# One layer's slot attention: turned queries and keys, and another order on four engines

## The chip, the cores and the metric

One core of a Trainium2 chip runs the whole program. The metric is the device time of one execution in microseconds. The core has five engines that work side by side, each with its own queue of instructions that it takes strictly in order: TensorE (PE, matrix products and transposes), VectorE (DVE), ScalarE (ACT), GpSimd (POOL) and SyncE (SP, which issues the DMAs). They meet only through semaphores. An engine that waits holds up everything behind the wait in its own queue.

## The reference, cut to what matters

A decoder layer over x of 32 sequences x 128 positions x 128 features: slot attention, then cross attention with 16 heads and a bias, then a feed-forward part with experts. The change touches the first part alone:

```python
q = swish(x @ Wq); k = swish(x @ Wk); v = x @ Wv       # x normalised; 4 heads of 32
f = log_sigmoid(x @ Wf) / 8;  s = 1 - exp(f)           # 64 slots a head
# per position t, per head:
hk = hk * exp(f_t) + k_t (x) s_t;  p = softmax((q_t / sqrt(32)) . hk)
hv = hv * exp(f_t) + s_t (x) v_t;  o_t = p . hv
o = o * rsqrt(mean(o * o) + 1e-5);  x = x + o @ Wo
```

The recurrence over t is computed in parallel: with E = exp(cumulative sum of f), the logits are E times a causal product of (q k^T) with s/E, and the outputs a causal product of (p E)(s/E)^T with v. The softmax is left unnormalised: its sum of exponentials rs goes into the last root as a floor, rsqrt(mean(o^2) + eps rs^2).

## The kernel before, in words

The program runs three stages, one after the other with a short overlap: slot attention over 16 pairs of sequences, cross attention over 32 sequences, and the experts over 8 groups of four. The change is in the first.

Slot attention is a software pipeline of ticks t = 0 to 19. In tick t each engine works at five ages: *gate* on pair t (normalised x turned, projected, its log-sigmoid), *turn* on pair t-1 (decay sums, swish, slots), *intra* on pair t-2 (attention, logits, softmax), *mix* on pair t-3 (outputs), *finish* on pair t-4 (projection, added to the stream). The order of the calls at the end of gsa_tensor, gsa_scalar, gsa_vector and gsa_pool is the order of the queues, written by hand. Ticks 6 to 13 are a loop; the others are written out, with the setup of the weights between ticks 0, 1, 2 and 3, and the first three steps of cross attention between ticks 16, 17, 18 and 19. Cross attention's step 0 begins only when the last pair is added to the stream (G["x1"]).

Within a tick of the kernel before, TensorE runs: attention scores (L431), slot_mix (L463), outputs turned (L481), decay_sums (L394), x turned (L379), slot_logits (L440), queries and keys turned (L411), the projection of queries, keys and gates (L386, called z here; one product of 512 columns for each of the two sequences), outputs (L473), slots turned (L421), values (L400), softmax weights turned (L451), output projection (L489). ScalarE computes the log-sigmoid of z in three passes over 1024 columns: |z| (L537), exp (L541), ln (L545); VectorE joins them to the log-sigmoid LS (L656). Then follow the sigmoid (L551, an exp of LS), the decays (L557), exp and exp(-) of the decay sums (L565, L566), and copies out of PSUM of what TensorE turned: x (L531), queries and keys (L578), slots (L584), values (L572), softmax weights (L594), outputs (L600, L606). ScalarE also takes the softmax's exp (L588) and the normalisation (L522). VectorE has the swish (L664), the masks (L680, L707), logits and maxima (L687, L693, L696), slots (L672), sums (L701, L717), the floor (L715, L720), the last product (L726) and the addition to the stream (L733). GpSimd spreads the queries over heads (L782), multiplies softmax weights by E (L800), squares the outputs (L788) and takes the root (L794). The setup's last products on TensorE are L278 to L283. In cross attention's steps, L1126 and L1131 are GpSimd's, L1036 is VectorE's normalisation that waits for GpSimd's root (L1119), and L871 is the first product of scores.

Of the kernel before, what the change touches and what calls it, by code (L numbers as in the profile page):

```python
# [25 lines left out]
EPS = 1e-5  # L26
# [24 lines left out]
def decoder(nc, x, ctx_in, fside, amask, kmask, g_wq, g_wk, g_wv, g_wf, g_norm, g_wo,  # L51
# [6 lines left out]
    with stack:  # L58
# [29 lines left out]
        minus_one = sb("minus_one", [128, 16])  # L88

# [215 lines left out]
        def setup_vector(dve):  # L305
# [42 lines left out]
        rr = carve([128, 2 * GH])  # L348
        on = carve([128, 2 * GH, GK])
# [4 lines left out]
        sg = carve([128, 2, 256])  # L354
        dec = carve([128, 2, 256])
        qk = carve([128, 2, 256])
# [3 lines left out]
            "silu", "qkTp", "qkT", "qbd", "csum", "eminus", "s", "sTp", "sT", "a", "am", "l", "vp", "v",  # L360
            "lgts", "mx", "shift", "p", "sum", "pp", "ppTp", "ppT", "b", "bm", "o", "un", "sq", "ss", "rt", "rt2", "r",
# [11 lines left out]
        def gsa_tensor(pe, t, par, gate, turn, intra, mix, finish, ahead):  # L373
            def x_turned():
                need(pe, G["xn"], t + 1)
                need(pe, G["sT"], t - 1)
                need(pe, G["onT"], t - 3)
# [4 lines left out]
            def queries_keys_gates():  # L382
                need(pe, G["xT"], t + 1)
                need(pe, G["silu"], t)
                for b in range(2):
                    last = nc.tensor.matmul(bank(b), xT[:, par, b, :], g_wqkf[:], start=True, stop=True)  # L386
                last.then_inc(G["z"], 1)

            def decay_sums():
# [4 lines left out]
                nc.tensor.matmul(bank(3), tri_centred[:], LS[:, :, 256:512], start=True, stop=True).then_inc(G["csum"], 1)  # L394
# [49 lines left out]
            def weights_turned():  # L444
                p = t - 2
# [31 lines left out]
            def outputs_turned():  # L477
                need(pe, G["on"], t - 3)
                need(pe, G["sT"], upto(t - 1, PAIRS))
                for b in range(2):  # L480
# [1247 lines left out]
```

## Time and profile before

| | us |
|---|---|
| median of three runs | 650.83 (649.04 to 657.33) |
| the profiled execution, its time | 655.97 |
| the profiled execution, its span | 654.2 |
| slot attention, first projection z of a pair | 9.24 |
| z of pair 3 | 56.49 |
| z of pair 15 | 199.01 |
| first scores of cross attention's step 0 (L871) | 255.66 |

The span runs from the first to the last instruction; the execution's own time is a little longer. Busy shares over the whole span are PE 83%, DVE 78%, ACT 67%, POOL 56%, but the three stages have different limits, so they say little of slot attention. In a row of a timeline the first number is the start, the second the length. TensorE's instructions overlap in their pipeline, and so do neighbours on ScalarE and VectorE, so the time that an instruction takes of its queue is the distance of its start to the next start. Products in float32 show as two records of a matmul each, transposes as one.

### The profile page before, as it was taken

Reading aid. Unit: us, or ns where it says so; the run is one execution under the profiler, and the core shown is the slowest. Engines: PE = TensorE matmul, PEld = TensorE weight load, DVE = VectorE, ACT = ScalarE, POOL = GpSimd, SP = SyncE. Lnnn points to the kernel's source line nnn. Section 1 sums busy time; section 2 is a strip of 40 time slices with the busy share of each in tenths; the row PEclk is TensorE's granted clock in tenths of the full one; section 3 lists DMA queues with packets and bytes.
Section 4 is the critical chain, followed back from the end, with each engine's and each line's share of the span. In section 5 each row is a group of like instructions: output and inputs, shape, how many; then the busy total and the mean of one; then the engine's idle time right before and its main releaser. Section 6 shows DMA issues by size and latency. Waiting matters only on the chain. (4 is left out here: it accounts for less than half of the span.)

```text
span 654.2 us, 16036 instructions
## 1 busy us (share of the span) xinstructions
PE 540.1 (83%) x4272; PEld 404.2 (62%) x4272; DVE 509.6 (78%) x2036; ACT 439.2 (67%) x1569; POOL 365.9 (56%) x365
## 2 busy tenths in 40 slices
PE   2589999999999765778878878877776799999986
PEld 1357777777778643555555555555544677878864
DVE  1446878878888625999999999999987688888872
ACT  3655787787786214999999999999996133333321
POOL 5123454453543457888888888888860344444430
PEclk9778999999999755999999999999997599999999
DMA  5930000000000033888888887788810000000000
GB/s 129 212 54 1 2 0 2 0 0 0 0 1 1 1 69 73 139 140 148 150 149 148 148 139 136 141 153 148 149 21 2 0 18 3 25 20 19 18 17 16
DMA packets 87510, 42.37 MB, mean 65 GB/s; under 512 B 7466, under 2 KB 87220, under 8 KB 87476
## 3 DMA queue, kind: packets, MB, share of 16 engines
q1 hardware_dynamic: 87476, 41.97, 35.2%
q8 instruction: 16, 0.26, 0.2%
q14 instruction: 18, 0.15, 0.1%
HBM read 39.86 MB, written 2.10 MB: 64 GB/s over the span
## 5 line engine op out<-in xcount | busy, mean ns | idle before, releaser
L957 ACT ACTIVATE c_P<-c_P,c_min 128x128 f32<-128x128 f32 x512 | 221.0, 636 | 0.0
L957 ACT ACTIVATION_READ_ACCUMULATOR c_P<-c_P,c_min 128x1 f32 x512 | 184.4, 435 | 0.0
L1126 POOL TENSOR_TENSOR c_bias<-c_fside,c_cm 128x2048 f32<-128x2048 f32 x32 | 145.5, 4546 | 3.0 <-DVE c_cm L1043 3.0
L1018 DVE CUSTOM_DVE_ANT_0 c_P<-banks,c_bias 128x128 f32<-128x128 f32 x512 | 117.4, 288 | 7.3 <-issue 4.1
L913 PE MATMUL banks<-ident,c_P 128*128 128x128 f32 x512 | 84.3, 289 | 28.1 <-ACT c_P L957 25.2
L913 PEld LDWEIGHTS banks<-ident,c_P 128*128 128x128 f32 x512 | 57.4, 145 | 47.2 <-ACT c_P L957 30.4
L1053 DVE COPY shared<-banks 128x512 f32<-128x512 f32 x96 | 66.1, 689 | 3.1 <-PE banks L913 3.1
L1468 POOL TENSOR_TENSOR xs<-shared,xs 128x512 fp32r<-128x512 f32 x8 | 10.8, 1352 | 89.3 <-ACT xs L1300 89.3
L1233 PE MATMUL banks<-um,lb_s 128*128 128x512 f32 x192 | 57.5, 416 | 2.7 <-ACT shared L1290 1.9
L1290 ACT ACTIVATE shared<-banks,bi_col 128x512 f32<-128x512 f32 x32 | 22.0, 688 | 41.1 <-PE banks L1233 41.1
L766 POOL TENSOR_TENSOR lower<-meanvar,minus_one 128x2 f32<-128x2 f32 x16 | 3.1, 197 | 80.3 <-DVE meanvar L647 80.1
L1233 PEld LDWEIGHTS banks<-um,lb_s 128*128 128x128 f32 x192 | 35.4, 194 | 19.3 <-ACT shared L1290 12.5
L1018 DVE DVE_READ_ACCUMULATOR2_ANT c_min<- 128x1 f32 x512 | 43.8, 86 | 0.0
L871 PE MATMUL banks<-shared,c_q 32*128 32x512 f32 x256 | 38.4, 670 | 1.3 <-DVE X L733 0.5
L473 PEld LDWEIGHTS banks<-shared 128*128 128x128 f32 x256 | 32.5, 200 | 7.1 <-issue 6.2
L924 PE MATMUL banks<-shared,c_vpad 128*32 128x128 f32 x1024 | 36.3, 285 | 0.6 <-ACT shared L978 0.6
L1295 ACT COPY shared<-banks 128x512 f32<-128x512 f32 x8 | 4.7, 587 | 44.6 <-PE banks L1207 44.6
L1131 POOL TENSOR_TENSOR shared<-c_k,k_mask 128x512 f32<-128x512 f32 x32 | 33.5, 1046 | 1.1 <-ACT c_k L973 1.1
L1257 PE MATMUL banks<-woT,shared 128*128 128x128 f32 x256 | 30.7, 278 | 3.2 <-DVE shared L1419 3.1
L1419 DVE SCALAR_TENSOR_TENSOR shared<-banks,neg_bi,shared 128x512 f32<-128x512 f32 x32 | 23.4, 748 | 12.6 <-PE banks L1233 12.3
L386 PE MATMUL banks<-g_wqkf,shared 128*128 128x512 f32 x64 | 32.6, 634 | 0.5 <-ACT shared L531 0.5
L800 POOL TENSOR_TENSOR shared<-shared 128x512 f32<-128x512 f32 x16 | 20.4, 1274 | 22.4 <-ACT shared L588 22.4
(195 smaller groups left out, 1444.3 us busy)
## 6 DMA issues: line engine op xcount, KB each, us to landing
c_fside<-in_fside_Bx16xSxS_dram SPq DMA_DIRECT2D x64, 512.0 KB, 7.2
X<-in_x_dram SPq DMA_DIRECT2D x4, 512.0 KB, 4.9
c_ctx<-in_ctx_dram SPq DMA_DIRECT2D x32, 64.0 KB, 5.2
out_dram<-shared SPq DMA_DIRECT2D x8, 256.0 KB, 2.3
kmask_sb<-in_mask_BxS_bf_dram SPq DMA_DIRECT2D x1, 512.0 KB, 7.0
c_P<-in_L_ffn_wi_dram SPq DMA_DIRECT2D x1, 256.0 KB
c_P<-in_L_ffn_wo_dram SPq DMA_DIRECT2D x1, 256.0 KB
c_P<-in_L_ffn_lora_B_dram SPq DMA_DIRECT2D x4, 64.0 KB
```

What stands on the lines that cost most here:

```text
L386: last = nc.tensor.matmul(bank(b), xT[:, par, b, :], g_wqkf[:], start=True, stop=True)
L473: last = nc.tensor.matmul(bank(6)[:, 128 * b + GK * h:128 * b + GK * h + GK], Bm[:, 4 * (h % 2) + 2 * b + h // 2, :], vS[:, q, b, GK * h:G ...
L871: nc.tensor.matmul(bank(SCORE_BANKS[i]), qx[rows, o, :], kbd[rows, o, :, :].rearrange("p j s -> p (j s)"), start=True, stop=True).then_inc ...
L913: last = nc.tensor.transpose(bank(2 + i % 2)[:, 128 * j:128 * j + 128], P[:, q, XG * i + j, :], ident[:])
L924: last = nc.tensor.matmul(bank(7)[32 * i:32 * i + 32, 0:128], vp[:, o, VPAD * i + 32 * j:VPAD * i + 32 * j + 32], PTs[:, o, i, 128 * j:128 ...
L957: last = nc.scalar.activation(P[:, par, h, :], P[:, par, h, :], ACT.Exp, bias=mn[:, par, h:h + 1], scale=-1.0, accum_out=rsx[:, par, h:h + 1])
L1018: last = nc.vector.tensor_tensor_reduce(out=P[:, o, h, :], in0=bank(SCORE_BANKS[i])[:, 128 * j:128 * j + 128], in1=fm[:, o, h, :], scale=- ...
L1053: nc.vector.tensor_copy(PTs[:, q, i, :], bank(2 + i % 2)).then_inc(C["ptD"], 1)
L1126: nc.gpsimd.tensor_tensor(fm[:, q, :, :], fs[:, q, :, :], bc(cm[:], XH), ALU.add).then_inc(C["fm"], 1)
L1131: nc.gpsimd.tensor_tensor(kbd[:, q, :, :], bc(kx[:], XG), inner(k_mask[:], 128), ALU.mult).then_inc(C["kbd"], 1)
L1233: last = nc.tensor.matmul(out, weight[:, a, :], moving[:, b, :], start=start and k == 0, stop=stop and k == len(PASSES) - 1, **also)
L1257: last = nc.tensor.matmul(bank(7)[:, 128 * b:128 * b + 128], hT[:, c, 128 * b:128 * b + 128], woT[:, c, :], start=(c == 0), stop=(c == FC ...
```

## The change

- Queries and keys come out of the projection already turned: for these, the weights are the standing operand and both sequences stream through at once (two products of 256 columns); the gates keep the old form (two of 256). The result fills bank 0 (queries and keys) and bank 1 (gates). The transposes L411, the copy L578 and their buffer qk are gone; the swish writes qkT itself.
- On ScalarE the three passes of the logarithm stand in one row, and the softmax's exp, the copies of outputs, slots and values come behind them.
- The softmax weights are turned in mix of the next tick instead of at the end of intra, on TensorE and on ScalarE; slot_mix comes behind decay_sums, and the turned outputs behind slot_logits.
- On VectorE the slots come ahead of the logits, the log-sigmoid ahead of the softmax sums. The floor (now two products and an addition) and the last product on the outputs are on GpSimd, in mix, one tick earlier than VectorE had the last product.

```diff
@@ tensors
+        slot_eps = sb("slot_eps", [128, 16])
...
-            fill(pool, (minus_half, -0.5), (minus_one, -1.0), (eps_tile, EPS), (ident, 0.0))
+            fill(pool, (minus_half, -0.5), (minus_one, -1.0), (slot_eps, GK * EPS), (eps_tile, EPS), (ident, 0.0))
...
+        ss2 = carve([128, 2 * GH])
...
-        sg = carve([128, 2, 256])
+        sg = carve([128, 512])
         dec = carve([128, 2, 256])
-        qk = carve([128, 2, 256])
@@ gsa_tensor
             def x_turned():
-                need(pe, G["onT"], t - 3)
+                need(pe, G["onT"], t - 4)
...
             def queries_keys_gates():
+                both = xT[:, par, :, :].rearrange("p b t -> p (b t)")
+                for w in range(2):
+                    nc.tensor.matmul(bank(0)[:, 256 * w:256 * w + 256], g_wqkf[:, 128 * w:128 * w + 128], both, start=True, stop=True)
                 for b in range(2):
-                    last = nc.tensor.matmul(bank(b), xT[:, par, b, :], g_wqkf[:], start=True, stop=True)
+                    last = nc.tensor.matmul(bank(1)[:, 256 * b:256 * b + 256], xT[:, par, b, :], g_wqkf[:, 256:512],
+                                            start=True, stop=True)
...
-            def qk_turned():
-                p = t - 1
-                need(pe, G["silu"], p + 1)
-                need(pe, G["xT"], upto(t + 1, PAIRS))
-                need(pe, G["onT"], t - 3)
-                for w in range(2):
-                    for b in range(2):
-                        i = 2 * w + b
-                        last = nc.tensor.transpose(bank(2)[:, 128 * i:128 * i + 128], qk[:, b, 128 * w:128 * w + 128], ident[:])
-                last.then_inc(G["qkTp"], 1)
...
             def s_turned():
-                need(pe, G["qkT"], p + 1)
+                need(pe, G["xT"], upto(t + 1, PAIRS))
+                need(pe, G["onT"], t - 3)
...
             def weights_turned():
-                p = t - 2
+                p = t - 3
...
             if mix:
-                slot_mix()
-            if finish:
-                outputs_turned()
+                weights_turned()
             if turn:
                 decay_sums()
+            if mix:
+                slot_mix()
             if gate:
                 x_turned()
             if intra:
                 slot_logits()
-            if turn:
-                qk_turned()
+            if finish:
+                outputs_turned()
...
-            if intra:
-                weights_turned()
@@ gsa_scalar
-            def qk_turned():
...
             def weights_turned():
-                p, q = t - 2, par
+                p, q = t - 3, 1 - par
...
             if turn:
                 sigmoids()
+            if mix:
+                weights_turned()
+            if turn:
+                decays()
+                decay_exps()
+            if gate:
+                x_turned()
             if finish:
                 outputs_turned()
             if gate:
-                x_turned()
-            if turn:
-                decays()
-                decay_exps()
-                qk_turned()
-            if gate:
                 absolutes()
+                exps()
+                logs()
             if intra:
                 slot_exps()
-            if gate:
-                exps()
             if mix:
                 outputs()
             if turn:
                 s_turned()
                 values()
-            if gate:
-                logs()
-            if intra:
-                weights_turned()
@@ gsa_vector
             def silu():
-                need(dve, G["qkTp"], p)
-                nc.vector.tensor_tensor(qk[:], banks[:, 0:2, 0:256], sg[:], ALU.mult).then_inc(G["silu"], 1)
+                need(dve, G["a"], p - 1)
+                nc.vector.tensor_tensor(qkT[:, q, :, :, :].rearrange("p w b t -> p (w b t)"), bank(0), sg[:],
+                                        ALU.mult).then_inc(G["silu"], 1)
...
             def mean_squares():
-                nc.vector.scalar_tensor_tensor(rt[:], rs[:, q, :], GK * EPS, rs[:, q, :], ALU.mult, ALU.mult).then_inc(G["rt"], 1)
                 need(dve, G["sq"], p + 1)
+                need(dve, G["rt2"], p)
                 nc.vector.tensor_reduce(ss[:], sq[:].rearrange("p (h v) -> p h v", v=GK), AX.X, ALU.add).then_inc(G["ss"], 1)
-                nc.vector.tensor_tensor(rt[:], rt[:], ss[:], ALU.add).then_inc(G["rt2"], 1)
-
-            def outputs_normalised():
...
             if ahead:
                 statistics()
+            if turn:
+                slots()
             if intra:
                 slot_logits()
                 slot_maxima()
-            if turn:
-                slots()
+            if gate:
+                log_sigmoid()
             if intra:
                 slot_sums()
+            if finish:
+                add_to_stream()
             if mix:
                 mean_squares()
-            if finish:
-                add_to_stream()
-            if gate:
-                log_sigmoid()
@@ gsa_pool
+            def floors():
+                p, q = t - 3, 1 - par
+                need(pool, G["sum"], p + 1)
+                need(pool, G["rt2"], p)
+                nc.gpsimd.tensor_tensor(rt[:], rs[:, q, :], rs[:, q, :], ALU.mult).then_inc(G["rt"], 1)
+                need(pool, G["rt"], p + 1)
+                nc.gpsimd.tensor_tensor(rt[:], rt[:], slot_eps[:, 0:2 * GH], ALU.mult).then_inc(G["rt1"], 1)
+
             def root():
                 p = t - 3
+                need(pool, G["ss"], p + 1)
+                need(pool, G["rt1"], p + 1)
+                need(pool, G["r"], p)
+                nc.gpsimd.tensor_tensor(ss2[:], rt[:], ss[:], ALU.add).then_inc(G["rt2"], 1)
                 need(pool, G["rt2"], p + 1)
                 need(pool, G["on"], p)
-                nc.gpsimd.tensor_tensor(rr[:], rt[:], minus_half[:, 0:2 * GH], ALU.pow).then_inc(G["r"], 1)
+                nc.gpsimd.tensor_tensor(rr[:], ss2[:], minus_half[:, 0:2 * GH], ALU.pow).then_inc(G["r"], 1)
+
+            def outputs_normalised():
+                p, q = t - 3, 1 - par
+                need(pool, G["r"], p + 1)
+                need(pool, G["onTp"], p)
+                nc.gpsimd.tensor_tensor(on[:], un[:, q, :].rearrange("p (h v) -> p h v", v=GK), inner(rr[:], GK),
+                                        ALU.mult).then_inc(G["on"], 1)
...
             if mix:
                 squares()
+                floors()
                 root()
+                outputs_normalised()
```

What follows is read from the programs' instruction lists. The tensors of this stage are carved out of one tile and all print as "shared"; "banks" is PSUM.

One tick of TensorE in the loop before, from the attention scores on:

```order
L431 MATMUL banks<-shared 128x256 x4
L463 MATMUL banks<-shared 128x128 x8
L481 MATMUL banks<-ident,shared 128x128 x2
L394 MATMUL banks<-shared,tri_centred 128x512
L379 MATMUL banks<-ident,shared 128x128 x2
L440 MATMUL banks<-shared 128x64 x8
L411 MATMUL banks<-ident,shared 128x128 x4
L386 MATMUL banks<-g_wqkf,shared 128x512 x2
L473 MATMUL banks<-shared 128x32 x8
L421 MATMUL banks<-ident,shared 128x128 x4
L400 MATMUL banks<-g_wv_sb,shared 128x128 x2
L451 MATMUL banks<-ident,shared 128x128 x4
```

The same tick now:

```order
L426 MATMUL banks<-shared 128x256 x4
L446 MATMUL banks<-ident,shared 128x128 x4
L399 MATMUL banks<-shared,tri_centred 128x512
L458 MATMUL banks<-shared 128x128 x8
L380 MATMUL banks<-ident,shared 128x128 x2
L435 MATMUL banks<-shared 128x64 x8
L477 MATMUL banks<-ident,shared 128x128 x2
L388 MATMUL banks<-shared,g_wqkf 128x256 x2
L390 MATMUL banks<-g_wqkf,shared 128x256 x2
L468 MATMUL banks<-shared 128x32 x8
L416 MATMUL banks<-ident,shared 128x128 x4
L405 MATMUL banks<-g_wv_sb,shared 128x128 x2
```

The turned queries and keys (L411) are gone, z is four products of 256 columns, the turned weights (was L451, now L446) stand behind the attention scores, ahead of slot_mix (was L463, now L458).

One tick of ScalarE before, from |z| on:

```order
L537 ACTIVATE shared<-banks 128x1024
L588 ACTIVATE shared<-shared 128x512
L541 ACTIVATE shared<-shared 128x1024
L600 COPY shared<-banks 128x256
L584 COPY shared<-banks 128x512
L572 COPY shared<-banks 128x256
L545 ACTIVATE shared<-shared 128x1024
L594 COPY shared<-banks 128x512
L522 ACTIVATE shared<-X,neg_mean,rstd 128x128 x2
L551 ACTIVATE shared<-shared 128x512
```

And now, from |z| to the copy of the turned weights:

```order
L531 ACTIVATE shared<-banks 128x1024
L535 ACTIVATE shared<-shared 128x1024
L539 ACTIVATE shared<-shared 128x1024
L576 ACTIVATE shared<-shared 128x512
L588 COPY shared<-banks 128x256
L572 COPY shared<-banks 128x512
L566 COPY shared<-banks 128x256
L516 ACTIVATE shared<-X,neg_mean,rstd 128x128 x2
L545 ACTIVATE shared<-shared 128x512
L582 COPY shared<-banks 128x512
```

The copy of the turned softmax weights (was L594, now L582) stood behind the logarithm and ahead of the normalisation; it now stands behind the whole row and the next pair's sigmoid (L545).

GpSimd at the end of the stage, from the squares of the last pair to cross attention's wide addition, before:

```order
L788 TENSOR_TENSOR shared<-shared 128x256
L794 TENSOR_TENSOR shared<-shared,minus_half 128x8
L1111 TENSOR_TENSOR X<-X,x_bias 128x128
L1126 TENSOR_TENSOR c_bias<-c_fside,c_cm 128x2048
L1131 TENSOR_TENSOR shared<-c_k,k_mask 128x512
L1116 TENSOR_TENSOR vareps<-meanvar,eps_tile 128x1
L1119 TENSOR_TENSOR rstd<-vareps,minus_half 128x1
```

And now:

```order
L760 TENSOR_TENSOR shared<-shared 128x256
L766 TENSOR_TENSOR shared<-shared 128x8
L768 TENSOR_TENSOR shared<-shared,slot_eps 128x8
L775 TENSOR_TENSOR shared<-shared 128x8
L778 TENSOR_TENSOR shared<-shared,minus_half 128x8
L784 TENSOR_TENSOR shared<-shared 128x256
L1104 TENSOR_TENSOR X<-X,x_bias 128x128
L1119 TENSOR_TENSOR c_bias<-c_fside,c_cm 128x2048
```

The last product (L784) stands ahead of cross attention's addition (was L1126, now L1119).

## Rows read from the trace of the kernel before

**Rows 1.** Stretches: us, busy PE, PEld, DVE, ACT, POOL, granted clock, DMA, GB/s
```profile
72.00:192.00 120.00, 114.19 (x868) 90.91 (x866) 100.17 (x182) 93.00 (x173) 58.54 (x82) 1.00 0.00 1
214.00:216.00 2.00, 1.87 (x10) 1.58 (x9) 1.22 (x3) 1.08 (x3) 1.26 (x3) 0.51 0.00 0
270.00:330.00 60.00, 47.79 (x531) 32.40 (x531) 56.30 (x344) 60.00 (x301) 52.54 (x40) 1.00 0.86 147
```

**Rows 2.** Timeline, TensorE, one tick of the loop: start, length, what
```profile
103.99 1.88 PE L386 MATMUL banks<-g_wqkf,shared 128*128 128x512 f32 x4
105.71 1.87 PE L473 MATMUL banks<-shared 128*128 128x32 f32 x16
...
107.88 0.61 PE L400 MATMUL banks<-g_wv_sb,shared 128*128 128x128 f32 x4
108.86 0.66 PE L451 MATMUL banks<-ident,shared 128*128 128x128 f32 x4 [0.36 <-POOL shared L800]
...
111.15 1.06 PE L463 MATMUL banks<-shared 64*128 64x128 f32 x16
112.35 0.44 PE L481 MATMUL banks<-ident,shared 128*128 128x128 f32 x2
112.62 1.02 PE L394 MATMUL banks<-shared,tri_centred 128*128 128x512 f32 x2
113.48 0.38 PE L379 MATMUL banks<-ident,shared 128*128 128x128 f32 x2
113.70 1.90 PE L440 MATMUL banks<-shared 128*128 128x64 f32 x16
115.43 0.61 PE L411 MATMUL banks<-ident,shared 128*128 128x128 f32 x4
115.88 1.88 PE L386 MATMUL banks<-g_wqkf,shared 128*128 128x512 f32 x4
```

**Rows 3.** Timeline, ScalarE, tick 1
```profile
24.09 1.02 ACT L537 ACTIVATE shared<-banks 128x1024 f32<-128x1024 f32 x1 [1.64 <-PE banks L386]
25.14 1.06 ACT L541 ACTIVATE shared<-shared 128x1024 f32<-128x1024 f32 x1
26.11 0.57 ACT L584 COPY shared<-banks 128x512 f32<-128x512 f32 x1
26.57 0.38 ACT L572 COPY shared<-banks 128x256 f32<-128x256 f32 x1
26.84 1.07 ACT L545 ACTIVATE shared<-shared 128x1024 f32<-128x1024 f32 x1
27.80 0.87 ACT L522 ACTIVATE shared<-X,neg_mean,rstd 128x128 f32<-128x128 f32 x2
```

**Rows 4.** Timeline, ScalarE, the softmax's exp in the tick of Rows 2
```profile
106.83 0.62 ACT L588 ACTIVATE shared<-shared 128x512 f32<-128x512 f32 x1
```

**Rows 5.** Timeline, GpSimd, behind it
```profile
107.53 1.27 POOL L800 TENSOR_TENSOR shared<-shared 128x512 f32<-128x512 f32 x1 [0.95 <-ACT shared L588]
```

**Rows 6.** Timeline, TensorE, tick 2 and the start of tick 3
```profile
41.15 0.66 PE L421 MATMUL banks<-ident,shared 128*128 128x128 f32 x4 [0.68 <-DVE shared L672]
41.64 0.61 PE L400 MATMUL banks<-g_wv_sb,shared 128*128 128x128 f32 x4
43.46 1.12 PE L451 MATMUL banks<-ident,shared 128*128 128x128 f32 x4 [1.21 <-POOL shared L800]
...
48.97 2.08 PE L431 MATMUL banks<-shared 64*128 64x256 f32 x8 [0.52 <-ACT f_bias L303]
```

**Rows 7.** Timeline, VectorE, last pair and start of cross attention
```profile
252.03 0.35 DVE L1036 TENSOR_SCALAR c_xn<-X,meanvar,rstd 128x128 f32<-128x128 f32 x1 [3.29 <-POOL rstd L1119]
252.30 0.42 DVE L726 TENSOR_TENSOR shared<-shared 128x256 f32<-128x256 f32 x1
255.18 0.42 DVE L733 TENSOR_TENSOR X<-banks,X 128x256 f32<-128x256 f32 x1 [2.46 <-PE banks L489]
```

**Rows 8.** Timeline, GpSimd, squares of the last pair
```profile
242.34 0.61 POOL L788 TENSOR_TENSOR shared<-shared 128x256 f32<-128x256 f32 x1 [6.02 <-ACT shared L600]
```

More of the change, by code:

```diff
@@ L353, in decoder @@
         LS = carve([128, 2, 512])
-        sg = carve([128, 2, 256])
+        sg = carve([128, 512])
         dec = carve([128, 2, 256])
-        qk = carve([128, 2, 256])
         G = {n: sem("g_" + n) for n in (
             "stats", "aggr", "vareps", "rstd", "lower", "neg", "xn", "xTp", "xT", "z", "abs", "exp1", "ln", "ls", "sig", "dec",
-            "silu", "qkTp", "qkT", "qbd", "csum", "eminus", "s", "sTp", "sT", "a", "am", "l", "vp", "v",
-            "lgts", "mx", "shift", "p", "sum", "pp", "ppTp", "ppT", "b", "bm", "o", "un", "sq", "ss", "rt", "rt2", "r",
+            "silu", "qbd", "csum", "eminus", "s", "sTp", "sT", "a", "am", "l", "vp", "v",
+            "lgts", "mx", "shift", "p", "sum", "pp", "ppTp", "ppT", "b", "bm", "o", "un", "sq", "ss", "rt", "rt1", "rt2", "r",
             "on", "onTp", "onT", "y", "x1")}
@@ L393, in decay_sums @@
                 need(pe, G["v"], p)
-                nc.tensor.matmul(bank(3), tri_centred[:], LS[:, :, 256:512], start=True, stop=True).then_inc(G["csum"], 1)
+                nc.tensor.matmul(bank(3), tri_centred[:], LS[:, 1, :], start=True, stop=True).then_inc(G["csum"], 1)
             def values():
@@ L479, in outputs_turned @@
                 need(pe, G["sT"], upto(t - 1, PAIRS))
+                need(pe, G["xT"], upto(t + 1, PAIRS))
                 for b in range(2):
@@ L550, in sigmoids @@
                 need(act, G["silu"], p)
-                nc.scalar.activation(sg[:], LS[:, :, 0:256], ACT.Exp).then_inc(G["sig"], 1)
+                nc.scalar.activation(sg[:], LS[:, 0, :], ACT.Exp).then_inc(G["sig"], 1)
             def decays():
@@ L556, in decays @@
                 need(act, G["s"], p)
-                nc.scalar.activation(dec[:], LS[:, :, 256:512], ACT.Exp, scale=1.0 / GATE_DIV).then_inc(G["dec"], 1)
+                nc.scalar.activation(dec[:].rearrange("p b m -> p (b m)"), LS[:, 1, :], ACT.Exp, scale=1.0 / GATE_DIV).then_inc(G["dec"], 1)
             def decay_exps():
@@ L572, in values @@
                 nc.scalar.copy(vS[:, q, :, :], bank(3)[:, 0:256].rearrange("p (b v) -> p b v", b=2)).then_inc(G["v"], 1)
-            def qk_turned():
-                p, q = t - 1, 1 - par
-                need(act, G["qkTp"], p + 1)
-                need(act, G["a"], p - 1)
-                nc.scalar.copy(qkT[:, q, :, :, :].rearrange("p w b t -> p (w b t)"), bank(2)).then_inc(G["qkT"], 1)
             def s_turned():
@@ L660, in silu @@
             def silu():
-                p = t - 1
+                p, q = t - 1, 1 - par
                 need(dve, G["sig"], p + 1)
-                need(dve, G["qkTp"], p)
-                nc.vector.tensor_tensor(qk[:], banks[:, 0:2, 0:256], sg[:], ALU.mult).then_inc(G["silu"], 1)
+                need(dve, G["a"], p - 1)
+                nc.vector.tensor_tensor(qkT[:, q, :, :, :].rearrange("p w b t -> p (w b t)"), bank(0), sg[:],
+                                        ALU.mult).then_inc(G["silu"], 1)
             def slots():
@@ L710, in mean_squares @@
             def mean_squares():
-                p, q = t - 3, 1 - par
-                need(dve, G["r"], p)
-                need(dve, G["sum"], p + 1)
-                nc.vector.scalar_tensor_tensor(rt[:], rs[:, q, :], GK * EPS, rs[:, q, :], ALU.mult, ALU.mult).then_inc(G["rt"], 1)
+                p = t - 3
                 need(dve, G["sq"], p + 1)
+                need(dve, G["rt2"], p)
                 nc.vector.tensor_reduce(ss[:], sq[:].rearrange("p (h v) -> p h v", v=GK), AX.X, ALU.add).then_inc(G["ss"], 1)
-                need(dve, G["ss"], p + 1)
-                need(dve, G["rt"], p + 1)
-                nc.vector.tensor_tensor(rt[:], rt[:], ss[:], ALU.add).then_inc(G["rt2"], 1)
-            def outputs_normalised():
-                p, q = t - 4, par
-                need(dve, G["r"], p + 1)
-                need(dve, G["onTp"], p)
-                nc.vector.tensor_tensor(on[:], un[:, q, :].rearrange("p (h v) -> p h v", v=GK), inner(rr[:], GK),
-                                        ALU.mult).then_inc(G["on"], 1)
             def add_to_stream():
@@ L736, in statistics @@
                 gsa_stats(dve, t + 1)
-            if finish:
-                outputs_normalised()
             if intra:
@@ L777, in heads_apart @@
                 p, q = t - 1, 1 - par
-                need(pool, G["qkT"], p + 1)
+                need(pool, G["silu"], p + 1)
                 need(pool, G["a"], p - 1)
```

1 line of the change is left out of this document (removed).

## The prediction

> **What bounds the kernel now.** I read the stretches first, then one tick of the loop on each engine, and last the two ends of the stage, where the ticks are not regular. Over 120 us of the steady part of slot attention TensorE is busy for 114.19 us, at a granted clock of 1.00, and VectorE for 100.17, ScalarE for 93.00 and GpSimd for 58.54 [rows 1]. The change touches nothing behind this stage, so all of its worth must come from slot attention's length: from the first z at 9.24 us to cross attention's first scores at 255.66.
>
> One tick is 11.89 us (115.88 less 103.99), and the reader should see in [rows 2] that TensorE waits only once that the row names: 0.36 us ahead of the turned softmax weights (L451), for GpSimd. That small wait is the end of a cycle through four engines: z starts at 0 and ends at 1.88; |z| follows on ScalarE at 1.92, the softmax's exp at 2.84 [rows 4], GpSimd's product at 3.54 [rows 5], L451 at 4.87, and from there TensorE runs L451 to L411 without a gap to the next z at 11.89. So the kernel before is bound twice over: by TensorE's own work (11.89 less 0.36, and some handovers) and by this cycle. Taking work from TensorE is worth something only if the cycle gets shorter too.
>
> **The steady tick.** I lay out the new tick from z = 0 with durations of the old one. TensorE loses L411, 0.45 us (115.43 to 115.88, [rows 2]). The four products of 256 columns in place of two of 512 stream the same columns. Four records of 512 columns take 1.72 us, 0.43 each, and the four of L411 with 128 columns 0.11 each: the time goes by the columns (4 x 0.11 = 0.44), and next to nothing is left for a weight load that stands beside it. So z stays 1.72 long and ends at 1.88. The Trainium skill ("TensorE: Matmul & The Clock Gate", Part 3, The mechanism) says that a weight load overlaps running matmuls only when its row group differs; all rows are used here, and z has twice the loads now. By that rule the sum would be about 5 us higher; the rows speak for the other.
>
> Then the row of the logarithm. |z| starts at 1.92. The exp behind it needs its result, so it starts 1.05 later (24.09 to 25.14, [rows 3], where the same dependence stood in tick 1), ln 1.09 after that (1.06 and the same 0.03), and the softmax's exp 0.96 after ln (26.84 to 27.80). That puts the softmax's exp at 5.02 instead of 2.84. Behind it in ScalarE's queue: this exp 0.52 (0.62 [rows 4] less the 0.10 that neighbours overlap), copy of the outputs 0.27, turned slots 0.46, values 0.27, normalisation 0.77, next sigmoid 0.52, and then the copy of the turned softmax weights, 0.57 to its end (lengths of the same shapes in [rows 3]). Together 1.92 + 1.05 + 1.09 + 0.96 + 0.52 + 0.27 + 0.46 + 0.27 + 0.77 + 0.52 + 0.57 + 0.04 for the handover = 8.44. Only then may slot_mix start. From it TensorE needs slot_mix 1.13 (between its length of 1.06 and the 1.20 to the next start), x turned 0.22, slot_logits 1.73, outputs turned 0.27 [rows 2], and the next z starts at **11.79**.
>
> The other way round leads to nearly the same place: softmax's exp at 5.02, GpSimd 0.70 later, L451 1.33 behind its start (107.53 to 108.86, [rows 2, 5]) at 7.05, then 0.45, and decay_sums 0.86 (112.62 to 113.48): 8.36. "A step later" is thus only two places later in TensorE's queue, while the softmax's exp is 2.18 us later: TensorE stands idle for about 1.1 us ahead of the turned weights in each tick. The gain on TensorE goes back into waiting, because the new cycle (z, the row on ScalarE, copy, slot_mix, logits, z) is as long as the old one. The tick goes from 11.89 to 11.8. Twelve of them lie between z of pair 3 and z of pair 15: **-1.2 us**, with bounds of +0.5 (each copy 0.02 to 0.03 longer, slot_mix 1.20) and -2.5 (slot_mix 1.06 and no handovers).
>
> What lies off this cycle I cost at nothing: VectorE loses the floor and the last product (L726 0.42, [rows 7]) but has spare time between maxima (done at about 2.6) and the log-sigmoid (from 5.2). The masks behind the squares' sum would end at 9.3, and slot_logits wants them at 9.9: 0.6 of cover. GpSimd gets four small products and the last product, 0.61 like its other product of that size [rows 8]: its tail ends near 10.8, and the next tick's work on it starts near 11.9. The sigmoid, swish and slots of the next pair are ready before their users.
>
> **The start.** Ticks 1 to 3 are a chain of waits, not a full TensorE, so here the change pays. Tick 1: z comes 0.43 earlier for want of L411, less the copy of x that now stands behind the exps; and the copies of slots and values stood between exp and ln (25.14 to 26.84 instead of 1.09: 0.6). That moves tick 2 by -1.0. In tick 2 L411 goes (-0.45). So do the wait for the slots (0.68, L421), which VectorE now makes ahead of the logits, and the wait for the softmax weights: L451 starts 1.82 behind L400, which takes 0.51 itself (-1.3). L451 itself stood ahead of the setup's products on which tick 3 waits, and blocked them for 0.9 (1.12 long, at the lower clock) [rows 6]. This makes -4.4 at the start of tick 3, from 48.97 to about 44.6. Tick 3 then has L451 in it and no L411: +0.9 - 0.45. **-3.9 us**, with bounds of -6 (the setup's products also find a warmer clock) and -2 (half of it is lost to a lower one, or to weights that land later).
>
> **The end.** For the last pair L726 stood on VectorE behind L1036, which waits for GpSimd's root of cross attention; then came the turn, projection and the addition at 255.18 [rows 7]. Now GpSimd makes the product, TensorE can project before L1036 is through, and the addition comes right behind L1036: 2.9 earlier (255.18 less 252.30). Against it, the product stands ahead of cross attention's wide additions on GpSimd, twice on the way to this L1036, each time 0.61 plus a handover of 0.1: +1.5. **-1.3 us**, bounds -3 and +1.5 (the projection is late after all).
>
> **Sum.** -1.2 - 3.9 - 1.3 = -6.4 us against the profiled execution's 655.97: 649.6. The median of the three runs is 5.1 lower, 650.83, so the same difference gives 644.4. Cross attention and the experts follow as they were, 6.4 us earlier. The runs before spread over 8 us, and about 2% (13 us) is what a measurement of this kernel can tell from no change.
>
> **Rivals.**
> - *TensorE alone sets the tick.* If ScalarE's row did not hold slot_mix back, the tick would be 11.89 - 0.45 - 0.36 = 11.1, twelve times -0.8, and with both ends -14.7: 636.1, 2.3% faster. For it: TensorE is the busiest engine. Against it: queues are in order and the row's eleven terms are all measured. 0.10.
> - *The second set of weight loads shows.* Four more loads per tick at 0.11 (as for L411's records, [rows 2]) stand in z, on the cycle: +0.44 x 12 = +5.3, 649.7. This is the time that the Trainium skill's rule on row groups, above, would give. 0.05.
> - *TensorE's clock falls in the loop.* The new idle stretch of 1.1 us a tick could do what a wait did after 212 us: a granted clock of 0.51, the lower level of 1.2 GHz, from 214 to 216 us [rows 1]. L451 takes 1.12 there where it takes 0.66 at full clock (at 43.46 and at 108.86, [rows 2, 6]). The part of the cycle on TensorE, z with 1.9 and slot_mix to the turned outputs with 3.3, would double where a spell covers it, so a spell costs 1 to 5 us. It decides the sign from 1.6 us a tick on (13 + 6.4 over twelve ticks). With 2 us a tick the time is 644.4 + 24 = 668.4, 2.7% slower. Against it: in cross attention TensorE is busy for 47.79 of 60 us, less than the 92% to come, and the clock is 1.00 throughout [rows 1]. 0.06 for a spell in nearly every tick, 0.11 for some, which end between 646 and 656.
> - *The change does not do what it says*: the weights turned a step later still wait. That is my forecast.
>
> **How the numbers follow.** The forecast has 0.68: 644.4, its own range 640 to 649. Faster by over 2% is the first rival and a little of the forecast's edge, 0.11. Slower by over 2% is the clock, 0.06. The rest, 0.83, is within 2%. The range goes down to the first rival (636) and up over the weight loads and a few spells of the lower clock, with the runs' own scatter: 635.5 to 656.
>
> **What would show it.** z to z in the loop at 11.8 and not 11.1. A wait of about 1.1 us ahead of the turned weights, released by GpSimd's product, and a short one ahead of slot_mix, released by ScalarE's copy. |z|, exp and ln 1.05 and 1.09 apart. z of pair 3 at about 52.6 instead of 56.49. VectorE busy less, with a gap ahead of the log-sigmoid. The last addition of the stage right behind L1036's counterpart. A tick of 11.1, a z longer than 1.9, or a granted clock under 1.00 between 60 and 190 us would prove me wrong.

## The result, and the profile after

The changed kernel takes 692.23 us (median of ten runs) against 655.82 of the kernel before in the same runs: a ratio of 1.0605, interval 1.0559 to 1.0652 (of the means of the runs, without one run of the kernel before that took 2687 us). The forecast was 644.4 us and a difference within 2%. Its profiled execution has a span of 688.1 us instead of 654.2.

| stretch (profiled executions) | before | after | forecast | measured difference |
|---|---|---|---|---|
| up to z of pair 3 | 56.49 | 51.94 | -3.9 | -4.6 |
| z of pair 3 to z of pair 15, twelve ticks | 142.52 | 180.50 | -1.2 | +38.0 |
| z of pair 15 to cross attention's step 0 | 56.65 | 60.72 | -1.3 | +4.1 |
| the rest of the span | 398.5 | 394.9 | 0 | -3.6 |

The loss is in the loop. The rest of the span lies between 394.9 and 399.9 us in the ten traces of this case, whatever the edit, so its -3.6 can't be put down to the change. The stretches of the changed kernel (us, busy PE, PEld, DVE, ACT, POOL, granted clock, DMA, GB/s) answer to [rows 1]:

```profile
60.00:72.00 12.00, 9.70 (x80) 8.53 (x80) 8.62 (x16) 8.66 (x16) 6.92 (x13) 1.00 0.01 1
72.00:192.00 120.00, 102.19 (x680) 81.50 (x676) 69.33 (x118) 69.11 (x124) 53.45 (x93) 0.84 0.00 0
```

Every engine is busy for less of the same 120 us than before, and the granted clock is 0.84 where it was 1.00. One tick on TensorE (start, length, what) answers to [rows 2]:

```profile
109.52 1.03 PE L388 MATMUL banks<-shared,g_wqkf 128*128 128x256 f32 x4
110.38 1.03 PE L390 MATMUL banks<-g_wqkf,shared 128*128 128x256 f32 x4
111.25 1.87 PE L468 MATMUL banks<-shared 128*128 128x32 f32 x16
...
113.42 0.61 PE L405 MATMUL banks<-g_wv_sb,shared 128*128 128x128 f32 x4
116.33 1.20 PE L485 MATMUL banks<-g_wo_sb,shared 128*128 128x128 f32 x4 [2.30 <-ACT shared L566]
117.46 2.08 PE L426 MATMUL banks<-shared 64*128 64x256 f32 x8
119.47 0.75 PE L446 MATMUL banks<-ident,shared 128*128 128x128 f32 x4
120.06 1.02 PE L399 MATMUL banks<-shared,tri_centred 128*128 128x512 f32 x2
121.01 1.16 PE L458 MATMUL banks<-shared 64*128 64x128 f32 x16
...
124.34 1.03 PE L388 MATMUL banks<-shared,g_wqkf 128*128 128x256 f32 x4
```

The reader should see the L485 row, the output projection. TensorE has done the values (L405) and then stands for 2.30 us until ScalarE's L566 has run. Ahead of the turned weights (L446), where the forecast had its 1.1 us, there is no wait at all. And what follows the wait is slow: the attention scores (L426) take 2.08 us, where the same shape took 1.13 in the kernel before. In the tick shown the lower clock has ended before the decay sums (L399, 1.02 us); in the next it still covers them (1.82 us at 135.19), and so the ticks alternate between 14.8 and 15.9 us. The same tick on ScalarE:

```profile
111.45 1.02 ACT L531 ACTIVATE shared<-banks 128x1024 f32<-128x1024 f32 x1 [1.36 <-PE banks L390]
112.50 1.06 ACT L535 ACTIVATE shared<-shared 128x1024 f32<-128x1024 f32 x1
113.59 1.06 ACT L539 ACTIVATE shared<-shared 128x1024 f32<-128x1024 f32 x1
114.55 0.61 ACT L576 ACTIVATE shared<-shared 128x512 f32<-128x512 f32 x1
115.07 0.35 ACT L588 COPY shared<-banks 128x256 f32<-128x256 f32 x1
115.33 0.59 ACT L572 COPY shared<-banks 128x512 f32<-128x512 f32 x1
115.80 0.39 ACT L566 COPY shared<-banks 128x256 f32<-128x256 f32 x1
116.07 0.89 ACT L516 ACTIVATE shared<-X,neg_mean,rstd 128x128 f32 x2
116.85 0.63 ACT L545 ACTIVATE shared<-shared 128x512 f32<-128x512 f32 x1
120.33 0.59 ACT L582 COPY shared<-banks 128x512 f32<-128x512 f32 x1 [2.86 <-PE banks L446]
```

|z|, exp and ln lie 1.05 and 1.09 us apart and the rest follows in the forecast's rhythm up to the sigmoid (L545). L566, the copy of the values out of bank 3, starts 6.28 us after z and ends at 6.67. Why does the projection want it? Because L485 writes into bank 3, from which L566 reads: the projection waits for g_v. In the kernel before, that copy was done while TensorE still turned the weights.

The clearest sign in this trace needs no experiment. Three z of the changed kernel, pairs 3, 4 and 5:

```profile
51.94 1.08 PE L388 MATMUL banks<-shared,g_wqkf 128*128 128x256 f32 x4
...
63.82 1.03 PE L388 MATMUL banks<-shared,g_wqkf 128*128 128x256 f32 x4
...
78.72 1.03 PE L388 MATMUL banks<-shared,g_wqkf 128*128 128x256 f32 x4
```

Between pairs 3 and 4 the projection is not yet in the tick (it starts with tick 4), and the tick is 11.88 us, near the forecast's 11.79. With it the next is 14.90, and the eleven to pair 15 (232.44) are 15.33 on average.

### The profile page after: what moved, and what is told of

Same layout as the page of the kernel before. It is cut to its first block, busy times and chain, and to the rows that moved or that the text cites. A ratio compares the mean times of both kernels' runs of the same rounds, so it can differ in the third digit from the quotient of the medians.

```text
span 688.1 us, 16013 instructions
## 1 busy us (share of the span) xinstructions
PE 551.3 (80%) x4272; PEld 419.8 (61%) x4272; DVE 491.9 (71%) x1988; ACT 433.6 (63%) x1553; POOL 384.3 (56%) x430
## 4 chain that ended last, share of the span: by engine, by line
PE 24%; DVE 18%; issue 8%; ACT 4%; DVEq 1%; POOL 0%; ACTq 0%; POOLq 0%
PE banks L1226 10%; DVE c_P L1011 8%; PE banks L1250 4%; PE banks L906 3%; ACT c_P L950 2%; DVE shared L1046 2%; DVE c_min L1011 2%; PE banks L864 1%; ACT shared L1283 1%; PE banks L917 1%; PE banks L1213 1%; PE banks L1207 1%; PE banks L1220 1%; DVE c_vpad L1066 1%; PE banks L893 1%
## 5 line engine op out<-in xcount | busy, mean ns | idle before, releaser
L950 ACT ACTIVATE c_P<-c_P,c_min 128x128 f32<-128x128 f32 x512 | 207.3, 487 | 0.0
L1119 POOL TENSOR_TENSOR c_bias<-c_fside,c_cm 128x2048 f32<-128x2048 f32 x32 | 145.5, 4546 | 0.6 <-DVE c_cm L1036 0.6
L950 ACT ACTIVATION_READ_ACCUMULATOR c_P<-c_P,c_min 128x1 f32 x512 | 143.2, 286 | 0.0
L906 PE MATMUL banks<-ident,c_P 128*128 128x128 f32 x512 | 80.9, 284 | 10.9 <-ACT c_P L950 9.2
L641 DVE SCALAR_TENSOR_TENSOR shared<-banks,shared 128x1024 f32<-128x1024 f32 x16 | 19.6, 1224 | 51.0 <-ACT shared L539 51.0
L893 PE MATMUL banks<-x_wT,shared 128*128 128x128 f32 x64 | 14.7, 311 | 37.0 <-DVE shared L1041 37.0
L485 PE MATMUL banks<-g_wo_sb,shared 128*128 128x128 f32 x64 | 18.1, 434 | 29.4 <-ACT shared L566 28.8
L468 PEld LDWEIGHTS banks<-shared 128*128 128x128 f32 x256 | 34.2, 209 | 6.4 <-DVE shared L693 5.7
L468 PE MATMUL banks<-shared 128*128 128x32 f32 x256 | 33.2, 287 | 5.3 <-DVE shared L693 5.3
L893 PEld LDWEIGHTS banks<-x_wT,shared 128*128 128x128 f32 x64 | 9.5, 188 | 43.7 <-issue 39.9
```

The source lines that it names most:

```text
L468: last = nc.tensor.matmul(bank(6)[:, 128 * b + GK * h:128 * b + GK * h + GK], Bm[:, 4 * (h % 2) + 2 * b + h // 2, :], vS[:, q, b, GK * h:G ...
L893: last = nc.tensor.matmul(bank(0)[:, 0:128], oTs[:], x_wT[:, 3, :], start=True, stop=True)
L906: last = nc.tensor.transpose(bank(2 + i % 2)[:, 128 * j:128 * j + 128], P[:, q, XG * i + j, :], ident[:])
L950: last = nc.scalar.activation(P[:, par, h, :], P[:, par, h, :], ACT.Exp, bias=mn[:, par, h:h + 1], scale=-1.0, accum_out=rsx[:, par, h:h + 1])
L1119: nc.gpsimd.tensor_tensor(fm[:, q, :, :], fs[:, q, :, :], bc(cm[:], XH), ALU.add).then_inc(C["fm"], 1)
```

## The experiments

All ratios are against the kernel before, run on the same chip. That kernel's runs spread from 648 to 657 us, so that differences under 1% stay open here; the length of a tick in the trace is the finer measure.

**The projection in another bank (e1).** Bank 7 is free at that place.

```diff
-                need(pe, G["v"], upto(t, PAIRS))
+                need(pe, G["x1"], t - 4)
-                    last = nc.tensor.matmul(bank(3)[...], onT[:, b, :], g_wo_sb[:], ...)
+                    last = nc.tensor.matmul(bank(7)[...], onT[:, b, :], g_wo_sb[:], ...)
 # weights_turned waits for G["x1"], t - 4; decay_sums no longer does
```

> The changed kernel, but the output projection (L485) is written to bank 7 instead of bank 3, so that it no longer waits for ScalarE's copy of the values (L566); it waits for nothing but its own operand, and the next turned softmax weights wait for the addition to the stream that reads it. Theory A (the step that failed: I left the projection's wait for the values' copy out of the layout, and that copy now stands behind the whole row of the logarithm): the 2.3 us wait ahead of L485 goes, the tick falls from 15.3 to 11.8-12.0 us, the clock is 1.00 again from 72 to 192 us, and the kernel takes 644 to 650 us, 0.985 to 0.995 of the kernel before. Theory B (the idle stretch of 1.1 us ahead of the turned weights or the new z lowers the clock by itself): the wait goes, but the clock stays near 0.84, the tick is 13 us or more, the time 660 us or more.

653.35 us, 1.0036 (0.9992 to 1.0081): 38.9 us below the changed kernel. The clock from 72 to 192 us is 1.00, the tick 12.18. TensorE:

```profile
116.51 1.03 PE L388 MATMUL banks<-shared,g_wqkf 128*128 128x256 f32 x4
...
120.86 0.61 PE L485 MATMUL banks<-g_wo_sb,shared 128*128 128x128 f32 x4
121.40 1.13 PE L425 MATMUL banks<-shared 64*128 64x256 f32 x8
123.97 0.63 PE L446 MATMUL banks<-ident,shared 128*128 128x128 f32 x4 [1.44 <-DVE X L707]
```

L485 follows without a wait. Theory A holds for the wait and the clock, B does not; the tick and the time miss A's ranges (11.8 to 12.0 and 644 to 650 us). The new wait of 1.44 us (1.34 in every other tick) is for the addition to the stream that reads bank 7, and I had made it. So one more step was needed:

**The same, and the addition to the stream ahead of the log-sigmoid on VectorE (e9).**

```diff
+            if finish:
+                add_to_stream()
             if gate:
                 log_sigmoid()
             if intra:
                 slot_sums()
-            if finish:
-                add_to_stream()
```

> e1_y_bank7 with VectorE's addition to the stream ahead of the log-sigmoid. In e1 the tick was 12.16 us, and TensorE waited 1.4 us ahead of the turned weights for this addition (in place of GpSimd's product), which my change of banks had put on its path. Here that wait is gone, and what is left is exactly the layout of the prediction: tick 11.8 us (11.7 to 11.9), a wait for GpSimd of about 1.1 us, clock 1.00, time 0.3 us x 12 less than e1.

650.67 us, 0.9963 (0.9922 to 1.0005). TensorE's tick, and its stretch from 72 to 192 us:

```profile
113.28 1.03 PE L388 MATMUL banks<-shared,g_wqkf 128*128 128x256 f32 x4
...
117.63 0.61 PE L485 MATMUL banks<-g_wo_sb,shared 128*128 128x128 f32 x4
118.17 1.14 PE L425 MATMUL banks<-shared 64*128 64x256 f32 x8
120.34 0.66 PE L446 MATMUL banks<-ident,shared 128*128 128x128 f32 x4 [1.03 <-POOL shared L791]
```

```profile
72.00:192.00 120.00, 108.29 (x863) 91.80 (x864) 88.44 (x152) 88.54 (x165) 70.03 (x122) 1.00 0.00 1
```

This is the tick of the prediction: the turned weights start 7.06 us after z (7.05 laid out) with a wait of 1.03 for GpSimd (1.1; 1.20 in every other tick), and the eleven ticks from pair 4 (65.63) to pair 15 (196.43) are 11.89 on average (11.79). For the steady tick the layout was right in the terms that it had, and it lacked one.

**Work in the idle stretch (e2).** Nobody reads these products; they take no wait away.

```diff
             def project_out():
                 need(pe, G["onT"], t - 3)
+                if not isinstance(t, int) or t < PAIRS:
+                    for i in range(5):
+                        nc.tensor.matmul(bank(7)[:, 0:256], ident[:], qkT[:, par, 0, :, :].rearrange("p b t -> p (b t)"), ...)
                 need(pe, G["v"], upto(t, PAIRS))
```

> The changed kernel with five products of 128x256 (about 2.1 us of TensorE at full clock) that nobody reads, issued ahead of the output projection's wait for the values, from tick 4 to 15, where TensorE would stand idle. They take nothing away from any wait. Theory A1 (half of the loss is the clock, which falls because of the idle stretch): clock 1.00 in the loop, tick 13.0 us, which is what the wait alone costs at full clock, time about 667 us instead of 692. Theory A2 (the clock falls for another reason, or the loss is all waiting): tick 15.3 us or longer, 692 us or more.

669.06 us, 1.0241 (1.0139 to 1.0343), 23 us *less* than the changed kernel, with more to compute. The added products are the L485 row, the projection is L488:

```profile
107.09 1.03 PE L388 MATMUL banks<-shared,g_wqkf 128*128 128x256 f32 x4
...
111.44 2.32 PE L485 MATMUL banks<-shared,ident 128*128 128x256 f32 x10
113.81 0.71 PE L488 MATMUL banks<-g_wo_sb,shared 128*128 128x128 f32 x4
...
120.29 1.03 PE L388 MATMUL banks<-shared,g_wqkf 128*128 128x256 f32 x4
```

```profile
72.00:192.00 120.00, 119.58 (x872) 99.73 (x871) 80.17 (x136) 80.41 (x147) 61.98 (x108) 1.00 0.00 0
```

The scores (L426) are back at 1.13, the clock at 1.00, and the tick is 13.20 us (13.0 expected). That splits the loss: of 3.45 us a tick above 11.88, 1.3 are the wait (2.30 in place of the 1.03 ahead of the turned weights that e9 shows) and 2.1 the lower clock (15.33 less 13.20). Eleven ticks give 14.5 and 23.4 us, together the 38 of the table.

**ScalarE's old order for this piece (e3).** |z|, softmax's exp, exp, outputs, slots, values, ln; all else as changed.

```diff
             if gate:
                 absolutes()
+            if intra:
+                slot_exps()
+            if gate:
                 exps()
-                logs()
-            if intra:
-                slot_exps()
             ...
+            if gate:
+                logs()
```

> The changed kernel with ScalarE's order of the kernel before for this piece: |z|, softmax exp, exp, outputs, slots, values, ln. Everything else as changed. Theory A (it is the values' copy behind the row that hurts): that copy ends 5.4 us after the start of z instead of 6.7, the wait ahead of the projection falls from 2.3 to 1.0 us, the wait for the softmax weights goes, the tick is about 12.2 us, the time 650 to 660 us. Theory B (the loss comes from the turned weights' new place): the tick stays above 14 us, the time above 675 us.

670.51 us, 1.0276 (1.0179 to 1.0373). The mechanism came as expected, the size did not:

```profile
110.13 0.61 PE L405 MATMUL banks<-g_wv_sb,shared 128*128 128x128 f32 x4
111.81 1.14 PE L485 MATMUL banks<-g_wo_sb,shared 128*128 128x128 f32 x4 [1.07 <-ACT shared L566]
112.88 2.08 PE L426 MATMUL banks<-shared 64*128 64x256 f32 x8
```

```profile
72.00:192.00 120.00, 111.42 (x770) 90.94 (x770) 78.12 (x135) 75.91 (x140) 60.55 (x105) 0.88 0.00 0
```

The wait for L566 is 1.07 (1.0 expected), but the clock is 0.88 and the eleven ticks are 13.50 on average (65.54 to 214.04): I had expected full clock and 650 to 660 us. The row costs 22 us of the changed kernel's 36 above the kernel before. A wait of the projection is left, and with it most of the rest: where the projection does not wait (e1, e9), the excess is gone.

**The row alone in the kernel before (e6).** Nothing else is changed.

```diff
             if gate:
                 absolutes()
+                exps()
+                logs()
             if intra:
                 slot_exps()
-            if gate:
-                exps()
             ...
-            if gate:
-                logs()
```

> The kernel before with one part of the change: ScalarE's |z|, exp, ln in one row, then the softmax's exp, outputs, slots, values, turned weights, normalisation. Nothing else. In the cycle that bounds the kernel before, the softmax's exp starts 2.18 us later after z (5.02 instead of 2.84), and all of it lies on the cycle: tick 14.1 us at full clock, 26 us more in all (677 us). If TensorE's idle stretch of 2.5 us a tick lowers its clock, as in the changed kernel, the tick is 15 to 17 us and the time 690 to 710 us. If the row were harmless by itself, the tick would stay 11.9.

707.84 us, 1.0835 (1.0757 to 1.0913), worse than the whole change. TensorE:

```profile
109.69 0.61 PE L400 MATMUL banks<-g_wv_sb,shared 128*128 128x128 f32 x4
112.84 1.11 PE L451 MATMUL banks<-ident,shared 128*128 128x128 f32 x4 [2.53 <-POOL shared L798]
```

Here the wait is at the turned weights, 2.53 us for GpSimd's product, behind the same values. It too lowers the clock (0.84 from 72 to 192 us) and the ticks are 15.0 to 16.5 us long. So each place of the turned weights has its price for the row: in the old one the softmax's exp is late, in the new one the values.

**The standing weights alone (e4).** Queries and keys turned by the projection, the transposes L411 and the copy L578 gone, orders as before.

```diff
+                both = xT[:, par, :, :].rearrange("p b t -> p (b t)")
+                for w in range(2):
+                    nc.tensor.matmul(bank(0)[:, 256 * w:256 * w + 256], g_wqkf[:, 128 * w:128 * w + 128], both, ...)
                 for b in range(2):
-                    last = nc.tensor.matmul(bank(b), xT[:, par, b, :], g_wqkf[:], ...)
+                    last = nc.tensor.matmul(bank(1)[:, 256 * b:256 * b + 256], xT[:, par, b, :], g_wqkf[:, 256:512], ...)
             ...
-            if turn:
-                qk_turned()
             ...
-                nc.vector.tensor_tensor(qk[:], banks[:, 0:2, 0:256], sg[:], ALU.mult)
+                nc.vector.tensor_tensor(qkT[:, q, ...], bank(0), sg[:], ALU.mult)
 # sigmoid, decays and decay sums read the halves of LS that belong to banks 0 and 1
```

> The kernel before with one part of the change: queries and keys turned by the projection itself (standing weights, two products of 256 columns, and two for the gates), no L411, no L578; all orders as before. By my prediction's rows the cycle through the softmax weights loses L411, 0.44 us a tick: tick 11.45, time 5 to 7 us below the kernel before (ratio 0.990). If the additional weight loads show in z (the rule on row groups), z is 0.44 longer and the tick is 11.9: no difference. If the clock falls, slower.

649.57 us, 0.9961 (0.9915 to 1.0008). The tick is 11.51 us (11.45 expected) and z lasts 1.78 us to the next start, where it was 1.72. By the doubled loads it would have been 2.16. The part is good for 0.4 us a tick, at the edge of what the times tell.

**The floor and the last product on GpSimd alone (e5).**

```diff
-                nc.vector.scalar_tensor_tensor(rt[:], rs[:, q, :], GK * EPS, rs[:, q, :], ALU.mult, ALU.mult)
+                nc.gpsimd.tensor_tensor(rt[:], rs[:, q, :], rs[:, q, :], ALU.mult)
+                nc.gpsimd.tensor_tensor(rt[:], rt[:], slot_eps[:, 0:2 * GH], ALU.mult)
             ...
-                nc.vector.tensor_tensor(rt[:], rt[:], ss[:], ALU.add)
+                nc.gpsimd.tensor_tensor(ss2[:], rt[:], ss[:], ALU.add)
             ...
-                nc.vector.tensor_tensor(on[:], un[:, q, :]..., inner(rr[:], GK), ALU.mult)
+                nc.gpsimd.tensor_tensor(on[:], un[:, q, :]..., inner(rr[:], GK), ALU.mult)
```

> The kernel before with one part of the change: floor and last product on the outputs on GpSimd, in mix; all other work and orders as before. Theory A (this part is harmless): the steady tick stays 11.8-11.9 us, the last pair's product no longer waits behind cross attention's normalisation, the end of the stage (z of pair 15 to cross attention's step 0) is 1 to 3 us shorter than 56.65, the time equal to or up to 0.5% below the kernel before. Rival: GpSimd's longer tail delays its work for the next pair or cross attention's wide additions more than that; the end is longer than 57 us and the time 0.3% or more above.

657.0 us, 1.0042 (0.9998 to 1.0087). The end of the stage is 55.53 us, 1.1 shorter than before, as theory A has it. The steady tick is not: 12.19 instead of 11.89.

```profile
119.79 1.06 PE L465 MATMUL banks<-shared 64*128 64x128 f32 x16
121.32 0.44 PE L483 MATMUL banks<-ident,shared 128*128 128x128 f32 x2 [0.47 <-POOL shared L800]
```

In the old order the outputs are turned (L483) early in TensorE's tick, where GpSimd's product, 1.64 us of root and 0.62 behind it, is 0.47 late. In the changed order they stand behind slot_logits and nothing waits. Both theories were half right, and I had not asked where the product is wanted when this part stands alone.

**A version meant to beat both (e8).** The projection in bank 7, the softmax's exp between |z| and exp, ln directly behind exp; the copy of the turned weights ahead of the sigmoid; on VectorE softmax sums and the addition to the stream ahead of the log-sigmoid.

```diff
+            if mix:
+                weights_turned()
             if turn:
                 sigmoids()
-            if mix:
-                weights_turned()
             ...
             if gate:
                 absolutes()
+            if intra:
+                slot_exps()
+            if gate:
                 exps()
                 logs()
-            if intra:
-                slot_exps()
 # the projection in bank 7 as in e1; the order on VectorE is not shown
```

> A version meant to be faster than both: the changed kernel with the output projection in bank 7, the softmax's exp back between |z| and exp (ln directly behind exp, then outputs, slots, values, normalisation), the copy of the turned softmax weights ahead of the next pair's sigmoid, and on VectorE softmax sums and the addition to the stream ahead of the log-sigmoid. By the same layout: turned weights without a wait, decay sums at 6.8 after z, slot_mix at 7.8, next z at 11.2. TensorE is then almost its own bound (11.1). Tick 11.2, time 638 to 646 us, 0.980 to 0.992 of the kernel before. If the tick comes out at 11.8 or more, another wait is missing from my layout.

644.84 us, 0.9868 (0.9815 to 0.9921): 1.3% under the kernel before, clear of the runs' scatter but under 2%. TensorE:

```profile
97.06 1.03 PE L388 MATMUL banks<-shared,g_wqkf 128*128 128x256 f32 x4
...
101.41 0.61 PE L485 MATMUL banks<-g_wo_sb,shared 128*128 128x128 f32 x4
101.95 1.14 PE L425 MATMUL banks<-shared 64*128 64x256 f32 x8
103.01 0.66 PE L446 MATMUL banks<-ident,shared 128*128 128x128 f32 x4
103.88 1.12 PE L398 MATMUL banks<-shared,tri_centred 128*128 128x512 f32 x2 [0.21 <-DVE shared L642]
104.94 1.16 PE L458 MATMUL banks<-shared 64*128 64x128 f32 x16
...
108.26 1.03 PE L388 MATMUL banks<-shared,g_wqkf 128*128 128x256 f32 x4
```

No wait but 0.21 us for the log-sigmoid; the tick is 11.20, as laid out.

## Why the prediction was wrong, by its own steps

**The step that failed** is the steady tick. "Behind it in ScalarE's queue" I listed every copy that the row pushes back, the values' among them, and asked of one alone, the turned weights, who waits for it. TensorE I let run from the values through the projection to the scores. The values' copy ends at 6.67 after z; the projection was to start at 4.4 and shares bank 3 with it. The tick of the layout is real (11.89 in e9, 11.88 between pairs 3 and 4), but the changed kernel does not run it: the omitted wait costs 1.3 us a tick and brings a lower clock, 2.1 more.

**The rivals.** The clock was named, at 0.06 and with 2 us a tick; it fell, and cost 2.1 us a tick, 23 us in all. Its cause was misplaced: the idle stretch of 1.1 us ahead of the turned weights does no harm (1.03 in e9, clock 1.00), the unseen one of 2.3 us does. TensorE alone as the bound (11.1) is not what the change reaches, but e8 comes within 0.1 of it. The second set of weight loads costs about 0.06 us in z (e4), in the changed kernel 0.01 (109.52 to 111.25 against 1.72). The Trainium skill's sentence that a weight load overlaps running matmuls only when its row group differs ("TensorE: Matmul & The Clock Gate", Part 3, The mechanism) is not borne out for these float32 products, with all rows in use; the same section also lets a load for the background weight buffer go ahead, and these rows fit that.

**The start** came out at -4.6 for -3.9 by luck: its terms did not come. z of pair 2 starts at 38.73 us, where it was 38.59, and the scores of tick 3 start at 46.33, where 44.6 was laid out. TensorE is through with the setup's products at 43.7, but tick 3 also waits for the setup's copy out of bank 6 (L304), and on ScalarE this copy stands behind the row of the logarithm as well. It is the same kind of omission as in the loop:

```profile
46.00 0.28 ACT L304 COPY f_bias<-banks 128x128 f32<-128x128 f32 x1
46.33 1.13 PE L426 MATMUL banks<-shared 64*128 64x256 f32 x8 [2.63 <-ACT f_bias L304]
```

e5 has the old orders in these ticks, L411's counterpart and both waits of tick 2. Its scores start at the same time, and so does z of pair 3, at 51.68 (51.94 in the changed kernel):

```profile
46.36 1.13 PE L433 MATMUL banks<-shared 64*128 64x256 f32 x8 [0.52 <-ACT f_bias L304]
```

What the two share is a granted clock of 1.00 from 44 to 52 us, where the trace of the kernel before has 0.50. The same stretch differs between kernels that run the same instructions up to there: e1 has 0.63 from 48 to 52 us and z of pair 3 at 55.95. So at the same clock nothing is left of the -4.6: it is the clock of that stretch, which the forecast had only in a bound. What sets it there is open. With start and end short of the forecast, even the tick as laid out (e9) gives 0.9963 and not the 0.990 that 6.4 us would be.

**The end** was forecast at -1.3 and measured +4.1. Alone (e5) the product on GpSimd gives -1.1, near what I worked out. With the other parts it is +1.3 in e1 (201.82 to 259.72) and e9 and -0.1 in e8, so some of the rest belongs to the projection's wait, which the two projections behind z of pair 15 still have (2.30 us at 239.25, 1.17 us at 251.02). How the remainder splits I did not separate. The addition right behind cross attention's normalisation is there:

```profile
292.43 0.34 DVE L1029 TENSOR_SCALAR c_xn<-X,meanvar,rstd 128x128 f32<-128x128 f32 x1 [3.97 <-POOL rstd L1112]
292.69 0.41 DVE L707 TENSOR_TENSOR X<-banks,X 128x256 f32<-128x256 f32 x1
```

**What lay off the cycle** at no cost did so in the changed order (masks, swish, slots, GpSimd's tail), but for GpSimd's tail this holds only because the outputs are turned later.

## What to carry to other kernels

When an instruction is pushed back in a queue, list for each instruction behind it not only who reads its result but who wants to overwrite what it reads: a copy out of a PSUM bank releases the bank, and the next product in that bank may be another stage's (here the projection's in the loop, and tick 3's wait for the setup's copy at the start). A layout of a tick is only as good as its list of waits, so write it from the waits in the code, one by one, for the bounding engine first. And a part that loses by itself (the row, +8%) can sit in a change whose other parts gain; timed part by part it shows at once.

## What the runs showed of the hardware that was not expected

TensorE's granted clock does not follow the length of the idle stretch alone. With 1.07 us of waiting in each tick directly behind outputs, turned slots and values (e3) it is 0.88 from 72 to 192 us; with 1.34 to 1.44 us behind the projection and the attention scores (e1) and with 1.03 to 1.20 there (e9) it is 1.00. With 2.3 us behind the values it is 0.84, and products that nobody reads, in the same place, bring it back to 1.00 and the kernel 23 us down. The place does not decide it alone either. In e3 the lower clock comes later behind the same wait from tick to tick (the projection takes 1.20 us at 71.13, 0.94 at 179.85). At 193.46 and 206.60 the projection takes 0.68 us behind waits of 1.07 and 1.18 us, and the clock is 1.00 from 192 to 214 us. What decides it, these runs don't tell.
